# A graph network in one program: held stores in the sort, the smoothing as one stream, the wide layer as one stage

## What was changed

In the sort, GpSimd waits, from the third set on, also for `before` of the round after the one that completed the set's records. The five steps of the smoothing become one stage, in which VectorE splits a group of blocks for step t + 1 as soon as it has ended the group for step t; TensorE has the first 20 blocks' products of seven destinations ahead of the last five blocks. The wide layer becomes one stage over its four pieces: weights come in pairs of buffers while another piece is computed, the sum of a column comes out of the relu itself, the squares take two instructions instead of seven, and mean, gain and bias of the normalization are folded into the second weights and an added row of ones instead of being applied to the hidden values. Clearing `z` and copying it to `y` are gone.

```diff
@@ bucket, GpSimd
                 if 4 * n % SET == 0:
-                    pool.wait_ge(s_pos, 4 * n // SET + 1)
+                    s = 4 * n // SET
+                    pool.wait_ge(s_pos, s + 1)
+                    if s >= PACED:            # PACED = 2, RECORD = 7
+                        pool.wait_ge(s_pre, min(NS + 1, s + RECORD + 2))
                 pool.wait_ge(s_rec, 2 * (n // 2) + 2)
@@ third_part
-        with nc.Fori(0, 5):
-            spread("step", h[:], h[:], start[:])
+        steps(nc, t, ps, C, dinv, many, left, h, tmp, start[:], 5)
@@ steps, VectorE
+            for n in range(NG):
+                split_rows(0, n)
+            for t in range(count):
+                dve.wait_ge(s_last, NG * (t + 1))
+                dve.wait_ge(s_upper, 2 * NG * (t + 1))
+                rarely(t)
+                for n in range(NG):
+                    end(t, n)
+                    if t + 1 < count:
+                        split_rows(t + 1, n)
@@ steps, TensorE
+            for t in range(count):
+                for d in range(AHEAD):
+                    if t:
+                        pe.wait_ge(s_added, NB * t + d - AHEAD + 1)
+                    for n in range(EARLY):
+                        if d == 0:
+                            split_is(t, n)
+                        for s in GROUPS[n]:
+                            product(t, s, d)
+                for n in range(EARLY, NG):
+                    split_is(t, n)
+                    for d in range(AHEAD):
+                        for s in GROUPS[n]:
+                            ins = product(t, s, d)
...
+                for d in range(AHEAD, NB):
+                    pe.wait_ge(s_added, NB * t + d - AHEAD + 1)
+                    for s in range(NB):
+                        ins = product(t, s, d)
+                    ins.then_inc(s_summed, 1)
@@ wide_layer, TensorE
+            turn_in(0)
+            for j in range(J):
+                for g in range(1, G_ + 1):
+                    x = G_ * j + g
+                    if x < G_ * J and (g > 1 or j == 0):
+                        turn_in(x)
+                    mix(x - 1)
+                if j + 1 < J:
+                    turn_in(G_ * (j + 1) + 1)
+                sum_up(j)
@@ wide_layer, VectorE
+                dve.wait_ge(s_relu, G_ * (j + 1))
+                link(dve.tensor_reduce(less, total, AX, ALU.add))
+                dve.tensor_scalar(less, less, -1.0 / N, None, ALU.mult).then_inc(s_mean, 1)
+                dve.wait_ge(s_squared, len(PARTS) * (j + 1))
+                link(dve.tensor_reduce(var, squares, AX, ALU.add))
...
+                link(dve.tensor_scalar(factors[:, 0:MC], c["ident"][0:MC, 0:MC], var, None, ALU.mult))
+                dve.tensor_scalar(factors[:, MC:MC + 1], less, var, cols[:, 2:3], ALU.mult, ALU.add).then_inc(s_fold, 1)
+                dve.wait_ge(s_rows, j + 1)
+                dve.tensor_copy(wide.w2[j % 2], ps[0:MC + 1, 4 + (G_ * (j + 1)) % 2, 0:C3]).then_inc(s_taken, 1)
@@ fourth_part
-        with nc.Fori(0, C9 // MC) as j:
-            now = bass.ds(j * MC, MC)
-            send(nc, "load_c", ...)
-            with ExitStack() as ctx2:
-                hidden(nc, c, Memory(nc, ctx2), ps, y, wide[0:MC, :], z, wc1, wc2[:], cols, spare)
-        move("keep_z", y[:], z[:])
+        wide_layer(nc, c, t, ps, y[:], wide, z[:], weights, spare)
```

More of the change, by code:

```diff
@@ L183, in bucket @@
     GATE, RECORD = 6, 7
+    PACED = 2
     NAMES, TABLES = 3, NS + 2
@@ L2920, in _, with steps, split_rows, rarely @@
                     sp.wait_ge(s_extra, 16 * len(more))
-def third_part(nc, m, x, h, tmp, spread):
+def steps(nc, m, ps, C, dinv, many, left, h, spare, start, count):
+    GROUPS = Spread.ENDS
+    NG, AHEAD, EARLY = len(GROUPS), Spread.AHEAD, 4
+    parts = m.sb("steps_parts", [P, 2, NB, 3, H], BF16)
+    scaled = m.sb("steps_scaled", [P, 2, NB, H])
+    rest = spare[:, 0:10, :].rearrange("p (i b) f -> p i b f", i=2)
+    left.room(m, "steps")
+    of = lambda v, bs: v[:, bs[0]:bs[-1] + 1, :]
+    part = lambda t, bs, n: parts[:, t % 2, bs[0]:bs[-1] + 1, n, :]
+    LS = len(Left.SEMS)
+    with stage(nc, "steps", "scaled", "rest", "upper", "last", "summed", "added", "step", "more",
+               *[f"{k}_{t}" for t in range(count) for k in Left.SEMS]) as (
+            block, s_scaled, s_rest, s_upper, s_last, s_summed, s_added, s_step, s_more, *sems):
+        of_step = [sems[LS * t:LS * t + LS] for t in range(count)]
+        @block.scalar
+        def _(act):
+            for t in range(count):
+                for n, bs in enumerate(GROUPS):
+                    x = NG * t + n
+                    act.wait_ge(s_scaled, x + 1)
+                    if t >= 2:
+                        act.wait_ge(s_summed, NB * (t - 1))
+                    act.copy(part(t, bs, 0), high(of(scaled[:, t % 2], bs))).then_inc(s_upper, 1)
+                    act.wait_ge(s_rest, x + 1)
+                    act.copy(part(t, bs, 1), high(rest[:, x % 2, 0:len(bs), :])).then_inc(s_upper, 1)
+        @block.vector
+        def _(dve):
+            link = Link(dve, s_step)
+            def split_rows(t, n):
+                x, bs = NG * t + n, GROUPS[n]
+                o, r = of(scaled[:, t % 2], bs), rest[:, x % 2, 0:len(bs), :]
+                dve.tensor_tensor(o, of(h, bs), bc(dinv[:, bs[0]:bs[-1] + 1], H), ALU.mult).then_inc(s_scaled, 1)
+                dve.wait_ge(s_scaled, x + 1)
+                if x >= 2:
+                    dve.wait_ge(s_upper, 2 * (x - 1))
+                dve.tensor_tensor(r, o, high(o), ALU.subtract).then_inc(s_rest, 1)
+                dve.wait_ge(s_rest, x + 1)
+                if t >= 2:
+                    dve.wait_ge(s_summed, NB * (t - 1))
+                dve.tensor_tensor(part(t, bs, 2), r, high(r), ALU.subtract).then_inc(s_last, 1)
+            def rarely(t):
+                with needed(dve, many):
+                    with dve.Fori(0, NB) as d:
+                        o = scaled[:, t % 2, bass.ds(d, 1), :].rearrange("p o f -> p (o f)")
+                        dve.wait_ge(of_step[t][Left.RING], d * NB + (NB + Left.RING))
+                        for k in range(3):
+                            dve.tensor_tensor(o, o, ps[:, 7, H * k:H * k + H], ALU.add).then_inc(s_more, 1)
+                            dve.wait_ge(s_more, d * 3 + (3 * NB * t + k + 1))
+                        dve.sem_inc(of_step[t][-1], 1)
+            def end(t, n):
+                bs = GROUPS[n]
+                for d in bs:
+                    y = NB * t + d
+                    dve.wait_ge(s_summed, y + 1)
+                    dve.tensor_reduce(h[:, d, :], ps[:, y % AHEAD, 0:3 * H].rearrange("p (k f) -> p f k", f=H), AX, ALU.add
+                                      ).then_inc(s_added, 1)
+                dve.wait_ge(s_added, NB * t + bs[-1] + 1)
+                o = of(h, bs)
+                link(dve.tensor_tensor(o, o, of(scaled[:, t % 2], bs), ALU.add))
+                link(dve.tensor_tensor(o, o, bc(dinv[:, bs[0]:bs[-1] + 1], H), ALU.mult))
+                link(dve.scalar_tensor_tensor(o, o, 0.2, of(start, bs), ALU.mult, ALU.add))
+            for n in range(NG):
[8 more added lines that the diff above has]
+                        split_rows(t + 1, n)
+        @block.tensor
+        def _(pe):
+            def rows(t):
+                return lambda s: parts[:, t % 2, s].rearrange("p k f -> p (k f)")
+            def product(t, s, d):
+                return pe.matmul(ps[:, (NB * t + d) % AHEAD, 0:3 * H], C[:, s, P * d:P * d + P], rows(t)(s), start=(s == 0),
+                                 stop=(s == NB - 1))
+            def split_is(t, n):
+                pe.wait_ge(s_last, NG * t + n + 1)
+                pe.wait_ge(s_upper, 2 * (NG * t + n + 1))
+            for t in range(count):
+                for d in range(AHEAD):
[11 more added lines that the diff above has]
+                            ins = product(t, s, d)
+                        if n == NG - 1:
+                            ins.then_inc(s_summed, 1)
+                with needed(pe, many):
+                    left.products(pe, ps[:, 7, 0:3 * H], rows(t), *of_step[t])
+                for d in range(AHEAD, NB):
+                    pe.wait_ge(s_added, NB * t + d - AHEAD + 1)
+                    for s in range(NB):
+                        ins = product(t, s, d)
+                    ins.then_inc(s_summed, 1)
+        @block.sync
+        def _(sp):
+            for t in range(count):
+                with needed(sp, many):
+                    left.load(sp, *of_step[t])
@@ L2925, in third_part @@
+def third_part(nc, ps, x, h, tmp, C, dinv, many, left):
     with ExitStack() as ctx:
@@ L2985, in _, with __init__, pairs @@
                 act.sqrt(var[:], var[:]).then_inc(s_root, 1)
-def hidden(nc, c, m, ps, y, memory, z, w1, w2, cols, spare, eps=1e-5):
-    PER = 2
+class Wide:
+    def __init__(self, m, a, te1, spare, memory):
+        self.a, self.te1 = a, te1
```

(147 more changed lines are left out.)

## What the kernel has to compute

```python
# part 3: smoothing, 5 steps; w = dinv[row] * dinv[col], with self loops
def step(h, _):
    m = segment_sum(w[:, None] * h[row], col, num_segments=n)
    return 0.2 * m + 0.8 * x, None

# part 4: C = 48, C3 = 144, C9 = 432
h = relu(batchnorm(gcn_conv(h, W_in, b_in, src, dst, n), g_in, be_in))          # 48 -> 144
h = batchnorm(relu(gcn_conv(h, Wc1, bc1, src, dst, n) + te1), g1, be1)          # 144 -> 432, the wide layer
h = batchnorm(relu(gcn_conv(h, Wc2, bc2, src, dst, n) + te2), g2, be2)          # 432 -> 144
return relu(batchnorm(gcn_conv(h, W_out, b_out, src, dst, n), g_out, be_out))   # 144 -> 48
```

## Where the time went without the edit

| | |
|---|---|
| time, median of 3 runs | 6512.73 us |
| profiled execution | 6507.9 us, span 6506.2 us |
| PE / DVE / ACT / POOL busy | 68% / 59% / 35% / 41% |
| 130 to 1590 us (stores of the sort) | PE 811.86, DVE 676.01, ACT 276.26, POOL 771.54 us busy |
| 5515 to 5750 us (smoothing) | PE 207.02, DVE 97.25 us busy, granted clock 0.93 |
| 5996 to 6280 us (wide layer and its edges) | PE 189.62, DVE 72.32, ACT 82.52 us busy, granted clock 0.63 |

### One profiled run, no edit

How to read it: one execution, slowest core, us unless ns; L and a number is a source line. 1 busy time by engine, 2 the same in 40 slices (tenths; PEclk the granted TensorE clock), 3 DMA queues, 4 the chain that set the end, 5 groups by cost and what they waited for, 6 DMA issues and landing times. The chain is left out here.

```text
span 6506.2 us, 186785 instructions
## 1 busy us (share of the span) xinstructions
PE 4439.1 (68%) x79424; PEld 3653.4 (56%) x79424; DVE 3850.5 (59%) x7907; ACT 2249.6 (35%) x7720; POOL 2664.7 (41%) x2702
## 2 busy tenths in 40 slices
PE   6555565662666649975996699489827755968677
PEld 3332333331555538865885688488725733867577
DVE  5544444444899957756775677477647446445144
ACT  2221221110666625543554355345500424000311
POOL 2455455455766616652663466156620520000000
PEclk6666555555899969986997899599958977978587
DMA  8111111122777633423341443243345433000000
GB/s 314 46 48 46 45 47 47 45 50 49 199 198 201 189 115 137 151 84 120 146 150 54 154 153 140 62 148 147 114 48 179 159 116 105 0 7 4 2 2 10
DMA packets 488150, 656.31 MB, mean 101 GB/s; under 512 B 316481, under 2 KB 370373, under 8 KB 484118
## 3 DMA queue, kind: packets, MB, share of 16 engines
q1 hardware_dynamic: 450965, 595.00, 29.0%
q0 software_dynamic: 33856, 48.44, 3.1%
q10 hardware_dynamic: 2496, 0.98, 0.1%
HBM read 464.16 MB, written 180.09 MB: 99 GB/s over the span
## 5 line engine op out<-in xcount | busy, mean ns | idle before, releaser
L299 POOL DMA_INDIRECT edges<-sb_bk_rec,sb_bk_pos x782 | 771.5, 987 | 765.5 <-DVE sb_bk_rec L513 541.2
L1681 ACT ACTIVATE sb_at_val<-banks,sb_at_prob 128x49 f32<-128x49 f32 x3800 | 773.5, 325 | 516.3 <-PE banks L1621 504.3
L1720 DVE TENSOR_REDUCE sb_at_tops<-banks 128x1 f32<-128x512 f32 x1000 | 626.1, 659 | 319.8 <-PE banks L1601 297.1
L1577 PE MATMUL banks<-sb_near,sb_at_hotT_d 128*128 128x49 bf16 x11100 | 619.1, 185 | 128.4 <-DMA sb_at_hotT_d<-rows_dst_t 65.3
L1535 POOL TENSOR_TENSOR sb_at_key<-sb_at_key,sb_at_attr 128x400 f32<-128x400 f32 (+1 forms) x400 | 371.0, 928 | 707.0 <-ACT sb_at_key L1665 616.2
L1579 PE MATMUL banks<-sb_queryp,sb_at_hotT_s 128*128 128x49 bf16 x11400 | 635.1, 186 | 12.7 <-issue 12.2
L1577 PEld LDWEIGHTS banks<-sb_near,sb_at_hotT_d 128*128 128x128 fp8e4 x11100 | 566.7, 97 | 133.5 <-issue 67.0
L1579 PEld LDWEIGHTS banks<-sb_queryp,sb_at_hotT_s 128*128 128x128 fp8e4 x11400 | 565.3, 96 | 15.6 <-issue 15.0
L1598 PE MATMUL banks<-sb_at_hotT_s,sb_off 128*128 128x512 fp8e4 x1000 | 375.0, 375 | 112.5 <-DVE sb_at_tops L1720 111.1
L1542 POOL TENSOR_TENSOR sb_at_val<-sb_at_val 128x490 f32<-128x490 f32 (+1 forms) x400 | 387.1, 968 | 65.4 <-ACT sb_at_val L1681 64.1
L520 DVE TENSOR_SCALAR sb_bk_pre<-banks 37x425 bf16<-37x425 f32 x49 | 29.1, 594 | 638.3 <-remote 599.9
(11 more groups left out here) (676 smaller groups left out, 10961.3 us busy)
## 6 DMA issues: line engine op xcount, KB each, us to landing
sb_at_attr<-attr SPq DMA_DIRECT2D x100, 760.0 KB, 7.2
sb_at_hotT_s<-rows_src_t SPq DMA_DIRECT2D x100, 608.0 KB
sb_at_hot_s<-rows_src SPq DMA_DIRECT2D x100, 608.0 KB
sb_at_hotT_d<-rows_dst_t SPq DMA_DIRECT2D x100, 592.0 KB
edges<-sb_pad SPq DMA_DIRECT2D x95, 460.0 KB
sb_gt_rec<-edges SPq DMA_DIRECT2D x25, 1748.0 KB
sb_we_hotT<-rows_dst_t SPq DMA_DIRECT2D x52, 592.0 KB, 4.1
attr<-sb_gt_rec SPq DMA_DIRECT2D x25, 760.0 KB
```

Of the source, the lines that this page charges most:

```text
L299: pool.indirect_dma_start(list1, bass.IndirectOffsetOnAxis(pos[:, t:t + 1], 0), rec[:, k, j, :], None).then_inc(sent[k], 16)
L1577: pe.matmul(ps[:, 0, H1 * j:H1 * j + H1], where, what, start=(n == 0), stop=(n == 2))
L1681: ins = act.mul(val[:, v % VB, j, 0, :], ps[:, 5, H1 * j:H1 * j + H1], prob[:, i % 2, k:k + 1])
L1720: dve.tensor_reduce(tops[:, i % 2, g:g + 1], ps[:, 3 + x % 2, 0:P * len(RG[g])], AX, ALU.max).then_inc(s_top, 1)
```

## Expected

The prediction took three stretches to follow one another, so their savings add, the sort's being the large one: 6512.7 - 275 (sort) - 32 (smoothing) - 50 (wide layer) = 6156 us, given as 6160 us, range 6110 to 6450.

## Timing with the edit

Run time went down by 3.2%.

The changed kernel takes 6308.27 us (median of 4 runs, 6297.35 to 6322.18) against 6512.61 us for the kernel before on the same chip: a ratio of 0.9684, 95% interval 0.9657 to 0.9712. That is 204 us less, 148 us more than the 6160 us predicted, and within the range.

A forecast was written before the change was run, and what follows sets the result against it.

The forecast's parts named there:

- the sort: Sort rounds: with stores right behind `before` and other work beside them, 24.0 us a round, 275 us saved over some 41 rounds.
- the smoothing: Smoothing stage: four of the five TensorE gaps, 48.1 us idle in all, close; 32 us saved.
- the wide layer: Wide layer's four pieces: 12 us less each from removed sum, shift, scaling, squares' wait, loads and barriers; 50 us saved in all.
- the way to the other side: Sort: stores stop other engines a fixed time after starting; round 35 us, 6611 us total, or near 31 and 6440; slower 0.06.

## Looking back

### Why the prediction had the direction right and its terms wrong

**The main cause of the 204 us** is three gains one behind the other: the wide layer 106 us, the held stores 64 us (80 us on a second chip), the smoothing 29 us. With the hold alone taken out of the changed kernel it took 6396.0 us against 6521.11 us for the kernel before on that chip, ratio 0.98 (0.9783 to 0.9818): the two later stages carry 125 us, the hold the rest.

**The sort: the step that failed.** The prediction took it that VectorE and TensorE would get through the rest of their round beside the stores once these began right behind `before`, for a round of 24.0 us and 275 us saved. The round came down from 30.7 to 28.8 us only. TensorE's results come late from some 8 us after an unbroken run of stores has begun until about 2.5 us after it ends, wherever the round then stands. Before, that fell behind VectorE's last work of the round, and `before` waited 14 us; after, it fell in the middle, ScalarE's copy of TensorE's transposes waited 10.4 us, and 4.6 us of work were left when the stores were through. The balance of a round, from one `before` to the next: ahead of the stores, beside them and behind them it was 7.7 + 20.3 + 2.7 us without the hold; with it 1.4 + 20.3 + 2.5 us and then 4.6 us of work. So 1.9 us a round, 84 us up to the last `before` (1418.6 against 1332.7 us, less the 1.5 us by which the first began earlier). 18 us of that went back at the end, as the held sets trail by more: from the last `before` to the last store's start it is 186.0 us instead of 168.2.

The prediction named this mechanism, as the way to the other side, with a round "near 31 us" where the same 8.8 us of work still run beside the stores, and gave it too little weight. The rows of the kernel before did not tell the two apart: every round had the stall at the same place and at the same time after the first store. The experiments did, by breaking the run of stores. With a wait for the landing after each fourth store, which adds 1.5 us of idle time four times a round, the late results all but vanished (of waits whose release the trace can't name, VectorE and ScalarE had 47.7 us in 800 us instead of 476). VectorE's rounds fell to 19.3 us while it ran ahead of the stores, and to 25.5 us once GpSimd's stores set the pace, and the kernel took 6205.1 us. With such a wait after each eighth store the stall came back 8.7 us into a burst, ended 2.3 us behind it, and the kernel took 6167.73 us. Each is one run, but they lie 110 and 147 us below the 6315 us estimated for the changed kernel there, whose four runs on the first chip spread over 25 us. So the cause of the stall is shown as far as this: it is the unbroken run of indirect stores, not their number in a round, not their rate over the round (which rose) and not the place in the round. A wait for landing breaks off the issuing and also limits how many stores are under way; which of the two counts was not tested.

What fills up, and why it is TensorE's results that suffer, stays open. Two candidates don't fit the rows. The stores' data do not pile up: the DMA engines move each store's bytes in a pulse of about 0.2 us, six pulses for six stores from 714 to 722 us after the change, while results were late. Nor is it the fetching of instructions as the trace shows it: in the kernel before, the round from 682.99 to 713.55 us moved no packet of instructions for any engine, and stalled like the others, with 14.0 us of waiting ahead of `before`.

**The smoothing: the size near, in part by luck.** The prediction took 32 us, from 48.1 us of idle time spread over five gaps of which four would close. From the first product to the last it is 199.2 us instead of 227.8, 28.6 us less. But 27.0 of the 48.1 us stood ahead of the first product, where they still are, and the four gaps between the steps were 5.3 us each, 21.1 us in all; 1.3 us are left inside the stream, so the gaps gave some 20 us. The other 9 us are faster products, a term the prediction did not have: TensorE is busy 198.1 us instead of 207.0 for the same 3125 products, at a mean granted clock of 0.98 instead of 0.94, as it no longer stands idle between steps.

**The wide layer: right in what was removed, but half the gain missed.** The sum had 12 us a piece for the reduction, the two passes over the hidden values, the squares and the loads. A piece fell by 25.7 us, from 58.5 to 32.8. The term left out is TensorE's clock. The prediction took the mixing (TensorE's transposes and first products of a piece) as fixed; its records were there to be read: TensorE busy 31 of 31 us at a granted clock of 0.50, behind 13 us in which it had 1.2 us of work. After the change it runs at 1.00 in three of four pieces, and VectorE's wait for it fell from 145 to 68 us over the four. When a pause of 14.2 us was put ahead of each piece, two of the four mixings ran at 0.50 throughout (33.8 and 32.2 us), the other two took about 20 us, and the kernel lost 41 us beyond the pauses. A pair of blocks took 2.56 us at half clock and takes 1.30 at full clock, so a mixing of 12 pairs loses 15 us. Before, three of them lost that, and the fourth, at 0.50 for its first 12 us, some 6 us; the first piece after the change still waits 4 us longer than the others. So 3 x 15 + 6 - 4 = 47 us of the 106 are the clock, an estimate from these stretches. The rest, 59 us, is what the prediction counted at 50; the loads and the start of a stage, taken at 3 us a piece, were 6.0 us where the trace of the second piece shows them. The Trainium skill, "TensorE: Matmul & The Clock Gate", section "HAM oscillation — how this bites in real kernels", tells of groups of matmuls with waits between them that each start at half the clock. The stretches agree: in the kernel before and in the paused kernel each of the four mixings has a granted clock of 0.50 in its first 2 us, behind 6.5 to 14.2 us with at most 1.2 us of work.

**The total** came out within the range since one term was 210 us too high and another 56 us too low. The width of the range, which the doubt over the sort had made, did the work; the sum did not. That the total fell inside is luck as much as foresight.

### What to carry to other kernels

When a stall ends with another engine's work, first find out whether the stall hangs on the place in the round or on the time since that work began: here the experiments that broke the run of stores told the two apart, and the records of one kernel could not. Long unbroken runs of indirect stores beside TensorE were better broken by a wait for their own landing, 1.5 us each, than merely started at another time: 6205.1 and 6167.73 us against some 6315. And where a stage lets TensorE go idle, read the granted clock of the busy stretch behind it: closing the gap may pay a second time there.

### What the runs showed that was not expected

- TensorE's results reached the waiting engines 4 to 11 us behind their records while GpSimd's indirect stores ran on unbroken for more than about 8 us, and 2.0 to 2.7 us past the last store. Most records look on time; a few show products 0.7 us apart that the trace gives no reason for.
- More waiting made GpSimd faster: with a landing awaited after every eighth store a set took 24.9 us, without it 28.8.
- After idle stretches of the same length (14 us), the same work ran once at 0.50 of the clock for all of 33.8 us and once at a mean of 0.86 for 19.6 us, though both began at 0.50.
